# Another order of the dense steps on three engines in the two hop stages of a graph kernel

## The chip, the cores and the metric

The program runs on one core of a Trainium2 chip. The metric is the device time of one execution in microseconds (us); lower is better. The engines have short names in all rows: PE is TensorE (PEld its weight loads), DVE is VectorE, ACT is ScalarE, POOL is GpSimd (it issues the indirect gathers), SP is SyncE (it issues the plain DMA transfers; its queue is SPq in the rows).

## The reference, cut to what matters

The program computes four graph layers over 100000 nodes with 32 features and 25000 edges. Each layer normalises its input, and adds its own output to it. The change touches what is done for the nodes without an edge while the third layer's messages are passed along. In the reference these nodes are not told apart; they go through the same lines:

```python
h = jnp.maximum(_layernorm(x, axis=-1), 0.0)
x = x + _L2_gnn_ref(h, edge_index)      # three hops, then acc / 4: a node without edges keeps h / 4
h = jnp.maximum(_layernorm(x, axis=-1), 0.0)
x = x + _L3_gnn_ref(h, edge_index, edge_attr_16, ...)
# _L3 for a node without edges: relu(concat([h, 0]) @ w2a + b2a) @ w2b + b2b
```

So for every node there is: add the earlier layer's result, layer norm, relu, add a quarter of that, layer norm, relu, a small two-layer perceptron, add. In the kernel these are the *dense steps*. They cover all nodes; nodes with edges are written again later.

## The kernel before, in words

The program is a row of stages with a barrier between them. Two of them, `hop_gather` for the hops 1 and 2, are the place of the change; they last from about 3238 to 3601 us and from about 3613 to 3969 us of the span. Each walks over 50 *blocks*. For a block POOL issues four gathers (`gx`), DVE multiplies (`hm`), PE transposes it (`pm`), DVE runs a scan and adds it to `MSG`, PE transposes back (`pr`), ACT copies (`ag`), and SP stores. The ring of gathered blocks is four deep.

Between the steps of the blocks lie the dense steps. There are 50 *items* of 2000 nodes, laid out 128 x 500. An item goes through stages numbered 0 to 16, and a *slot* t runs on every engine all stages that are due at it: stage k of item i is due at slot t = 3i + k. So three successive slots make one *period*, in which each stage runs once, for some item; six or so items are in work. There are 164 slots, 82 to a hop, spread evenly over the 50 blocks: one or two slots to a block. Within a slot each engine takes its stages in the order in which its function (`dense_tensor`, `dense_scalar`, `dense_vector`) lists them; engines meet only through semaphores. No engine skips an instruction that waits.

The stages of one item, by the names that the rows show:

- 0 (SP): load `yi` (from yf) and `xi` (from x0f); in rows both are `basis`. The load of item i waits until stage 2 of item i-2 has read the buffers.
- y3 (ACT): scale and shift `yi`; stage 2 in this kernel. x1 (stage 2, DVE): add `xi`.
- cen1 (stage 3, PE): centre, a 128x500 product; then sq1 and rl1 (ACT): its square and its relu.
- var1 (stage 4, PE): four small products, the variance, out 125x4 each; then inverse 1 (DVE: `ve`, `rc`) and root 1 (ACT: `rt`).
- sd1 (stage 5, PE): four transposes that spread the root; then on DVE h1 and x2.
- cen2, sq2, rl2 (stage 7), var2, inverse 2, root 2 (stage 8), sd2 and h2 (stage 9): the second layer norm in the same way.
- pa and ga (stage 11), pb and gb (stage 12): the two halves of the hidden layer, each a product (`pab`) and a relu; both products use one PSUM tile.
- o (stage 13): two products into `po` on PE, then the addition on DVE (`o`).
- ot (stage 15): four transposes into `po`, then a copy by ACT; stage 16 (SP) stores it. SP waits for that copy before it goes on to the next load.

In a period, slot A holds the stages 3, 9, 12, 15; slot B the stages 4, 7, 13; slot C the stages 2, 5, 8, 11. (In rows cen1 and cen2 are both `cen`; the line tells them apart, as `HDW` is one big tile that holds x, h, sq, rl and ga.) All numbers are float32.

Of the kernel before, what the change touches and what calls it, by code (L numbers as in the profile page):

```python
# [23 lines left out]
ACT, ALU, AX = mybir.ActivationFunctionType, mybir.AluOpType, mybir.AxisListType  # L24

N, F, E = 100000, 32, 25000
P, Q = 128, 4
# [7 lines left out]
NB = N // Q // BLOCKS  # L35
NP = NB // 4
# [22 lines left out]
def after(e, sem, n):  # L59

    if not isinstance(n, int) or n > 0:
        e.wait_ge(sem, n)
# [1324 lines left out]
def due(t, stage):  # L1387

    i, r = divmod(t - stage, 3)
    return i if r == 0 and 0 <= i < BLOCKS else None  # L1390
# [33 lines left out]
def five(t):  # L1424

    return t[:, 0:NB].rearrange("p (n c) -> p n c", c=NP)
# [19 lines left out]
def dense_variance(e, g, d, l, i):  # L1446

    s = d["s"]
    e.wait_ge(s[f"rl{l}"], i + 1)
    e.wait_ge(s[f"sq{l}"], i + 1)  # L1450
    for n in range(4):
        mm = e.matmul(d[f"cen{l}"][0:NP, n * Q:(n + 1) * Q], d[f"sq{l}"][:, n, :], g["mean"][:, 0:P:F], start=True, stop=True)  # L1452
    mm.then_inc(s[f"var{l}"], 1)


def dense_spread(e, g, d, l, i):

    s = d["s"]
    e.wait_ge(s[f"rt{l}"], i + 1)
    for n in range(4):  # L1460
        mm = e.transpose(d["sd"][:, n * NP:(n + 1) * NP], d[f"rt{l}"][:, n * Q:(n + 1) * Q, :], g["ident"][0:NP, 0:NP])
    mm.then_inc(s[f"sd{l}"], 1)


def dense_inverse(e, g, d, l, i):

    s = d["s"]
    e.wait_ge(s[f"var{l}"], i + 1)
    e.tensor_scalar(d[f"ve{l}"][:, :], d[f"cen{l}"][0:NP, 0:4 * Q], LN_EPS, None, ALU.add).then_inc(s[f"ve{l}"], 1)
    e.wait_ge(s[f"ve{l}"], i + 1)  # L1470
    after(e, s[f"rt{l}"], i)
    e.reciprocal(d[f"rc{l}"][:, :], d[f"ve{l}"][:, :]).then_inc(s[f"rc{l}"], 1)


def dense_root(e, g, d, l, i):

    s = d["s"]
    e.wait_ge(s[f"rc{l}"], i + 1)
    after(e, s[f"sd{l}"], i)
    e.activation(d[f"rt{l}"][:, :, :], bc(d[f"rc{l}"][:, :], F), ACT.Sqrt).then_inc(s[f"rt{l}"], 1)  # L1480


def dense_tensor(e, g, d, t):

    s, BD = d["s"], g["BD"]
    i = due(t, 4)
    if i is not None:
        dense_variance(e, g, d, 1, i)
    i = due(t, 8)
    if i is not None:  # L1490
        dense_variance(e, g, d, 2, i)
    i = due(t, 15)
    if i is not None:
        e.wait_ge(s["o2"], i + 1)
        for n in range(4):
            mm = e.transpose(d["po"][0:NP, n * P:(n + 1) * P], d["o"][:, n, :], g["ident"])
        mm.then_inc(s["ot"], 1)
    i = due(t, 13)
    if i is not None:
        e.wait_ge(s["ga"], i + 1)  # L1500
        e.wait_ge(s["gb"], i + 1)
        after(e, s["oc"], i)
        e.matmul(d["po"][:, 0:NB], BD["w2bA"], d["ga"], start=True, stop=False)
        e.matmul(d["po"][:, 0:NB], BD["w2bB"], d["gb"], start=False, stop=True).then_inc(s["o"], 1)
    i = due(t, 12)
    if i is not None:
        e.wait_ge(s["ga"], i + 1)
        e.matmul(d["pab"][:, 0:NB], BD["w2aB"], d["h2"][i % 2], start=True, stop=True).then_inc(s["pb"], 1)
    i = due(t, 11)
    if i is not None:  # L1510
        e.wait_ge(s["h2"], i + 1)
        after(e, s["gb"], i)
        e.matmul(d["pab"][:, 0:NB], BD["w2aA"], d["h2"][i % 2], start=True, stop=True).then_inc(s["pa"], 1)
    i = due(t, 9)
    if i is not None:
        e.wait_ge(s["h1"], min(i + 2, BLOCKS))
        dense_spread(e, g, d, 2, i)
    i = due(t, 7)
    if i is not None:
        e.wait_ge(s["x2"], i + 1)  # L1520
        after(e, s["ve2"], i)
        e.matmul(d["cen2"][:, 0:NB], g["centre"], d["x"][i % 3], start=True, stop=True).then_inc(s["cen2"], 1)
    i = due(t, 5)
    if i is not None:
        after(e, s["h2"], i - 1)
        dense_spread(e, g, d, 1, i)
    i = due(t, 3)
    if i is not None:
        e.wait_ge(s["x1"], i + 1)
        after(e, s["ve1"], i)  # L1530
        e.matmul(d["cen1"][:, 0:NB], g["centre"], d["y"], start=True, stop=True).then_inc(s["cen1"], 1)


def dense_scalar(e, g, d, t):

    s, V = d["s"], g["V"]
    i = due(t, 15)
    if i is not None:
        k = i % 2
        e.wait_ge(s["ot"], i + 1)  # L1540
        after(e, s[f"oo{k}"], 16 * (i // 2))
        e.copy(d["ot"][:, k].rearrange("p q n f -> p n q f"), d["po"][0:NP, :].rearrange("p (n q f) -> p n q f", q=Q, f=F)).then_inc(s["oc"], 1)
    i = due(t, 12)
    if i is not None:
        e.wait_ge(s["pb"], i + 1)
        after(e, s["o"], i)
        e.activation(d["gb"], five(d["pab"]), ACT.Relu, bias=V["b2aB"]).then_inc(s["gb"], 1)
    i = due(t, 11)
    if i is not None:
        e.wait_ge(s["pa"], i + 1)  # L1550
        after(e, s["o"], i)
        e.activation(d["ga"], five(d["pab"]), ACT.Relu, bias=V["b2aA"]).then_inc(s["ga"], 1)
    i = due(t, 8)
    if i is not None:
        dense_root(e, g, d, 2, i)
    i = due(t, 4)
    if i is not None:
        dense_root(e, g, d, 1, i)
    i = due(t, 7)
    if i is not None:  # L1560
        e.wait_ge(s["cen2"], i + 1)
        after(e, s["var2"], i)
        e.activation(d["sq2"], five(d["cen2"]), ACT.Square).then_inc(s["sq2"], 1)
        after(e, s["h2"], i)
        e.activation(d["rl2"], five(d["cen2"]), ACT.Relu).then_inc(s["rl2"], 1)  # L1565
    i = due(t, 3)
    if i is not None:
        e.wait_ge(s["cen1"], i + 1)
        after(e, s["var1"], i)
        e.activation(d["sq1"], five(d["cen1"]), ACT.Square).then_inc(s["sq1"], 1)  # L1570
        after(e, s["h1"], i)
        e.activation(d["rl1"], five(d["cen1"]), ACT.Relu).then_inc(s["rl1"], 1)
    i = due(t, 2)
    if i is not None:
        k = i % 2
        e.wait_ge(s[f"yi{k}"], 16 * (i // 2 + 1))
        e.activation(d["yi"][k], d["yi"][k], ACT.Identity, bias=V["c3"], scale=V["a3"]).then_inc(s["y3"], 1)


def dense_vector(e, g, d, t):  # L1580

    s, V = d["s"], g["V"]
    i = due(t, 4)
    if i is not None:
        dense_inverse(e, g, d, 1, i)
    i = due(t, 8)
    if i is not None:
        dense_inverse(e, g, d, 2, i)
    i = due(t, 13)
    if i is not None:  # L1590
        e.wait_ge(s["o"], i + 1)
        after(e, s["ot"], i)
        e.scalar_tensor_tensor(d["o"], five(d["po"]), V["b2b"], d["x"][i % 3], ALU.add, ALU.add).then_inc(s["o2"], 1)
    i = due(t, 9)
    if i is not None:
        e.wait_ge(s["sd2"], i + 1)
        e.wait_ge(s["rl2"], i + 1)
        after(e, s["pb"], i - 1)
        e.tensor_tensor(d["h2"][i % 2], five(d["sd"]), d["rl2"], ALU.mult).then_inc(s["h2"], 1)
    i = due(t, 5)  # L1600
    if i is not None:
        e.wait_ge(s["sd1"], i + 1)
        e.wait_ge(s["rl1"], i + 1)
        after(e, s["x2"], i)
        e.tensor_tensor(d["h1"], five(d["sd"]), d["rl1"], ALU.mult).then_inc(s["h1"], 1)
        e.wait_ge(s["h1"], i + 1)
        after(e, s["o2"], i - 2)
        after(e, s["cen2"], i - 2)
        e.scalar_tensor_tensor(d["x"][i % 3], d["h1"], 0.25, d["y"], ALU.mult, ALU.add).then_inc(s["x2"], 1)
    i = due(t, 2)  # L1610
    if i is not None:
        k = i % 2
        e.wait_ge(s["y3"], i + 1)
        e.wait_ge(s[f"xi{k}"], 16 * (i // 2 + 1))
        after(e, s["x2"], i)
        after(e, s["cen1"], i)
        e.tensor_tensor(d["y"], d["xi"][k].rearrange("p (n c) -> p n c", c=NP), d["yi"][k].rearrange("p (n c) -> p n c", c=NP), ALU.add).then_inc(s["x1"], 1)


def run_rows(runs, i):  # L1620
# [601 lines left out]
```

## Time and profile before

| what | us |
|---|---|
| median of three runs (lowest, highest) | 4595.85 (4595.06, 4601.27) |
| the profiled execution, its own time | 4562.76 |
| its span, first to last instruction | 4560.9 |
| PE, DVE, ACT, POOL busy over the span | 2839.7, 3024.6, 1498.5, 2652.8 |
| mean granted TensorE clock (1 is 2.4 GHz, 0.5 is 1.2 GHz) | 0.811 |

The profiled execution is 33 us shorter than the median of the runs that were timed without a profile. Differences within one profile are therefore carried over to the median, not the absolute times. A measurement of this kernel can tell a difference from none at about 0.2%, 9 us.

### The profile page before, as it was taken

The page shows a single profiled execution, that of the slowest core. Times are in us where ns is not written, and L with a number is a line of the kernel's source. Part 1 is how long each engine was busy: PE and PEld are TensorE (multiplying, and loading weights), DVE is VectorE, ACT ScalarE, POOL GpSimd, SP SyncE. Part 2 cuts the span into 40 slices and gives each one's busy share as a digit, 9 for nine tenths or more (in the row PEclk, how much of TensorE's full clock was granted, in tenths as well). Part 3 has the DMA queues.
Part 4 walks back from the last instruction along what each step waited for, and adds up shares of the span by engine and source line. Part 5 has one row for each costly group of instructions (what it writes and reads, how often), then busy time and mean ns, then how long its engine had stood idle before and what let it go on. Part 6 is the DMA issues. An engine that isn't in the chain of part 4 may idle for free. (4 is left out here: it accounts for less than half of the span.)

```text
span 4560.9 us, 48313 instructions
## 1 busy us (share of the span) xinstructions
PE 2839.7 (62%) x12009; PEld 1683.3 (37%) x12009; DVE 3024.6 (66%) x7349; ACT 1498.5 (33%) x3259; POOL 2652.8 (58%) x2658
## 2 busy tenths in 40 slices
PE   1655454545467764777647777456488778677753
PEld 0444442222223233232333333333244444356643
DVE  2767675666689998999878888656344344467521
ACT  1555553333322222333223332223244344323221
POOL 4788876777711126555566656756455355477476
PEclk9655665677789998999989999655599788889877
DMA  7333332444422212444224442599696566589300
GB/s 187 54 50 49 47 50 46 101 106 102 100 70 64 68 50 38 66 67 66 50 39 71 71 68 49 42 63 63 64 86 80 54 72 80 53 37 37 17 11 10
DMA packets 371110, 284.97 MB, mean 62 GB/s; under 512 B 127330, under 2 KB 369924, under 8 KB 370151
## 3 DMA queue, kind: packets, MB, share of 16 engines
q0 software_dynamic: 92896, 35.52, 26.5%
q1 hardware_dynamic: 275678, 229.23, 17.5%
q10 hardware_dynamic: 2264, 17.12, 1.1%
q8 instruction: 106, 1.74, 0.2%
q14 instruction: 166, 1.36, 0.1%
HBM read 165.54 MB, written 132.81 MB: 65 GB/s over the span
## 5 line engine op out<-in xcount | busy, mean ns | idle before, releaser
L202 POOL DMA_INDIRECT gx<-runs,ptrI x800 | 759.7, 950 | 498.1 <-issue 215.5
L1143 PE MATMUL py<-Wl,TT 128*128 128x512 f32 x1200 | 625.7, 625 | 30.0 <-DVE prod L1233 30.0
L1090 POOL TENSOR_TENSOR zv<-zv,yz 128x500 f32<-128x500 f32 x150 | 186.9, 1246 | 613.5 <-DVE zv L1220 491.0
L189 POOL DMA_INDIRECT gx<-runs,ptrI x400 | 383.5, 959 | 140.7 <-issue 94.1
L1233 DVE TENSOR_TENSOR prod<-py,cf 128x512 f32<-128x512 f32 x600 | 409.2, 682 | 22.8 <-PE py L1143 19.3
L1242 DVE TENSOR_REDUCE msg<-prod 128x32 f32<-128x512 f32 x600 | 408.0, 680 | 20.5
L681 POOL DMA_INDIRECT table<-av,ai x200 | 324.7, 1623 | 113.2 <-issue 57.3
L1143 PEld LDWEIGHTS py<-Wl,TT 128*128 128x128 f32 x1200 | 206.5, 201 | 238.9 <-ACT TT L1177 95.2
L1177 ACT COPY TT<-ptt 128x512 f32<-128x512 f32 x150 | 87.9, 586 | 538.5 <-PE ptt L1134 538.5
L297 POOL DMA_INDIRECT HDW<-in_x,inI x200 | 205.4, 1027 | 92.2 <-issue 60.1
L2032 POOL DMA_INDIRECT out_x<-ot,outI x200 | 194.7, 974 | 104.7 <-ACT ot L2087 55.6
L174 DVE RECIPROCAL sd<-sd 128x256 f32<-128x256 f32 (+1 forms) x150 | 222.3, 1482 | 47.8 <-ACT sd L111 47.4
L727 PE MATMUL ps<-MSG,G 100*128 100x257 bf16 (+2 forms) x1200 | 206.9, 352 | 65.4 <-ACT found L773 64.6
L915 POOL DMA_INDIRECT gx<-table,srcI x200 | 189.5, 947 | 79.2 <-issue 66.5
L915 POOL DMA_INDIRECT gx<-table,dstI x200 | 189.4, 947 | 61.0 <-issue 61.0
L174 DVE RECIPROCAL sdz<-sdz 128x500 f32<-128x500 f32 x50 | 163.6, 3273 | 84.3 <-ACT sdz L111 84.2
L712 PE MATMUL pe<-mw,S 128*128 128x96 bf16 x800 | 72.8, 279 | 207.4 <-DVE mw L865 207.4
L96 PE MATMUL cen<-x,consts 128*128 128x256 f32 (+1 forms) x300 | 127.9, 521 | 102.0 <-DVE x L1738 95.3
L727 PEld LDWEIGHTS ps<-MSG,G 100*128 100x128 bf16 x1200 | 138.9, 132 | 113.5 <-issue 76.5
L1452 PE MATMUL cen<-consts,HDW 128*125 128x4 f32 x800 | 110.9, 262 | 105.0 <-ACT HDW L1565 50.8
L1134 PE MATMUL ptt<-consts,T 128*128 128x128 f32 x600 | 101.0, 292 | 109.1 <-DVE T L1216 109.1
L1317 POOL TENSOR_TENSOR HDW<-v,HDW 128x256 f32<-128x256 f32 x150 | 111.0, 740 | 88.7 <-DVE v L1339 70.5
(390 smaller groups left out, 7468.0 us busy)
## 6 DMA issues: line engine op xcount, KB each, us to landing
yz<-yf SPq DMA_DIRECT2D x150, 250.0 KB, 2.9
yf<-zv SPq DMA_DIRECT2D x150, 250.0 KB, 2.4
runs<-ag SPq DMA_DIRECT2D x300, 64.0 KB, 1.7
gx<-runs,ptrI POOLq DMA_INDIRECT x1200, 5.9
row<-srcflat SPq DMA_DIRECT2D x200, 64.0 KB
xi<-xsd SPq DMA_DIRECT2D x100, 128.0 KB, 11.1
table<-in_x ACTq DMA_DIRECT2D x1, 12500.0 KB, 44.2
tb<-table SPq DMA_DIRECT2D x50, 250.0 KB
```

What stands on the lines that cost most here:

```text
L174: dve.reciprocal(t["rs"], t["sd"]).then_inc(s["rs" + n], 1)
L189: e.indirect_dma_start(dst[:, k, q, :], None, src, index_column(table, i, q)).then_inc(s[f"got{k}"], 16)
L202: e.indirect_dma_start(dst[:, r, q, :], None, src, index_column(table, i, q)).then_inc(s[f"got{r}"], 16)
L297: e.indirect_dma_start(g["gx0"][:, r, q, :], None, g["a"]["x"], index_column(g["inI"], i, q)).then_inc(g["gotx"][r], 16)
L681: e.indirect_dma_start(g["table"], bass.IndirectOffsetOnAxis(ap=ai[:, k, q:q + 1], axis=0), av[:, k, q, :], None, compute_op=ALU.add).then ...
L727: mm = e.matmul(out[:, lo:hi], G[:, k, h, q * P:(q + 1) * P], g["TAB"][:, h, c0:c0 + hi - lo], start=(h == 0 and w == 0), stop=(h == 1 and ...
L915: e.indirect_dma_start(gx[:, k, w, q, :], None, g["table"], index_column(table, i, q)).then_inc(s[f"got{k}"], 16)
L1090: e.tensor_tensor(zv[:, k], zv[:, k], yz[:, k], ALU.add).then_inc(s["zy"], 1)
L1143: e.matmul(py[bank[q]][:, :], TT[:, k, q, :], Wl[:, :, :], start=True, stop=True).then_inc(s["y"], 1)
L1233: e.tensor_tensor(prod[:, q % 2], py[bank[q]][:, :].rearrange("p (f k) -> p f k", f=F), bc_first(cf[:, k, q].rearrange("p a b -> p (a b)") ...
L1242: e.tensor_reduce(msg[:, q, :], prod[:, q % 2], AX.X, ALU.add).then_inc(s["red"], 1)
L2032: e.indirect_dma_start(g["out"], index_column(g["outI"], i, q), ot[:, i % RING, q, :], None, bounds_check=N - 1, oob_is_err=False).then_in ...
```

## The change

No instruction is added or taken away; the same instructions stand in another order on PE, ACT and DVE. Two stage numbers change: y3 is due at stage 1 instead of 2 (slot B instead of C, one slot earlier) and is first there, and DVE's addition o at stage 14 instead of 13 (slot C instead of B, one slot later).

```diff
 def dense_tensor(e, g, d, t):
-    i = due(t, 4)      dense_variance(e, g, d, 1, i)
-    i = due(t, 8)      dense_variance(e, g, d, 2, i)
-    i = due(t, 15)     transposes of o into po
+    i = due(t, 12)     product pb
     i = due(t, 13)     two products into po
-    i = due(t, 12)     product pb
     i = due(t, 11)     product pa
+    i = due(t, 4)      dense_variance(e, g, d, 1, i)
+    i = due(t, 5)      dense_spread(e, g, d, 1, i)
+    i = due(t, 8)      dense_variance(e, g, d, 2, i)
     i = due(t, 9)      dense_spread(e, g, d, 2, i)
+    i = due(t, 15)     transposes of o into po
     i = due(t, 7)      product cen2
-    i = due(t, 5)      dense_spread(e, g, d, 1, i)
     i = due(t, 3)      product cen1
 def dense_scalar(e, g, d, t):
     (ot 15, gb 12, ga 11)
+    i = due(t, 1)      y3
     (root 8, root 4, square and relu 7, square and relu 3)
-    i = due(t, 2)      y3
 def dense_vector(e, g, d, t):
-    i = due(t, 4)      dense_inverse(e, g, d, 1, i)
-    i = due(t, 8)      dense_inverse(e, g, d, 2, i)
-    i = due(t, 13)     o
+    i = due(t, 14)     o
     (h2 9, h1 and x2 5, x1 2)
+    i = due(t, 4)      dense_inverse(e, g, d, 1, i)
+    i = due(t, 8)      dense_inverse(e, g, d, 2, i)
```

(The bodies are shortened here to their names; they are as in the listing above.)

PE, one period of hop 1, from the variance in slot B to cen1 in slot A. Before (L1452 the variances, L1503 and L1504 the products into `po`, L1522 cen2, L1513 pa, L1508 pb, L1461 the spreads sd1 and sd2, L1496 the transposes of o, L1531 cen1; L1851 and L1855 belong to the blocks):

```order
L1452 MATMUL cen<-consts,HDW 125x4 x4
L1503 MATMUL po<-HDW,bds 128x500
L1504 MATMUL po<-gb,bds 128x500
L1522 MATMUL cen<-HDW,consts 128x500
L1851 MATMUL pm<-consts,hm 128x128
L1855 MATMUL pr<-consts,scans 128x128
L1452 MATMUL cen<-consts,HDW 125x4 x4
L1513 MATMUL pab<-HDW,bds 128x500
L1461 MATMUL sd<-consts,rt 128x125 x4
L1496 MATMUL po<-consts,o 125x128 x4
L1508 MATMUL pab<-HDW,bds 128x500
L1461 MATMUL sd<-consts,rt 128x125 x4
```

PE at the same place in the changed kernel, where the lines have moved (L1495 and L1496 are now the products into `po`, L1526 cen2, L1501 pa, L1489 pb, L1520 the transposes of o):

```order
L1495 MATMUL po<-HDW,bds 128x500
L1496 MATMUL po<-gb,bds 128x500
L1452 MATMUL cen<-consts,HDW 125x4 x4
L1526 MATMUL cen<-HDW,consts 128x500
L1851 MATMUL pm<-consts,hm 128x128
L1855 MATMUL pr<-consts,scans 128x128
L1501 MATMUL pab<-HDW,bds 128x500
L1461 MATMUL sd<-consts,rt 128x125 x4
L1452 MATMUL cen<-consts,HDW 125x4 x4
L1489 MATMUL pab<-HDW,bds 128x500
L1461 MATMUL sd<-consts,rt 128x125 x4
L1520 MATMUL po<-consts,o 125x128 x4
```

In slot B the two products into `po` moved ahead of var1; in slot C pa and sd1 moved ahead of var2; in slot A the transposes of o moved behind pb and sd2.

DVE, slots B and C of the same period, before (L1469 and L1472 an inverse, L1593 o, L1605 h1, L1609 x2, L1617 x1):

```order
L1469 TENSOR_SCALAR ve<-cen 125x16
L1472 RECIPROCAL rc<-ve 125x16
L1593 SCALAR_TENSOR_TENSOR o<-po,vecs,HDW 128x500
L1469 TENSOR_SCALAR ve<-cen 125x16
L1472 RECIPROCAL rc<-ve 125x16
L1605 TENSOR_TENSOR HDW<-sd,HDW 128x4x125
L1609 SCALAR_TENSOR_TENSOR HDW<-HDW 128x4x125
L1617 TENSOR_TENSOR HDW<-basis 128x4x125
```

DVE there in the changed kernel (L1587 o, L1599 h1, L1603 x2, L1611 x1):

```order
L1469 TENSOR_SCALAR ve<-cen 125x16
L1472 RECIPROCAL rc<-ve 125x16
L1587 SCALAR_TENSOR_TENSOR o<-po,vecs,HDW 128x500
L1599 TENSOR_TENSOR HDW<-sd,HDW 128x4x125
L1603 SCALAR_TENSOR_TENSOR HDW<-HDW 128x4x125
L1611 TENSOR_TENSOR HDW<-basis 128x4x125
L1469 TENSOR_SCALAR ve<-cen 125x16
L1472 RECIPROCAL rc<-ve 125x16
```

Inverse 2 moved behind x1; o stands at the same place among these, but is now part of slot C.

## Rows read from the trace of the kernel before

**Rows 1.** cen1, steady stretches: window, us, PE and PEld busy (instructions), PEclk, DMA share, GB/s.

```profile
3300.80:3597.40 296.60, 24.86 (x47) 6.90 (x47) 0.90 0.73 78
3633.20:3932.10 298.90, 24.76 (x44) 6.71 (x44) 0.87 0.67 73
```

**Rows 2.** Two single periods, all of PE; columns as above, without PEld.

```profile
3425.70:3437.60 11.90, 9.36 (x45) 1.00 0.82 89
3451.10:3464.60 13.50, 11.18 (x44) 0.87 0.54 76
```

**Rows 3.** Timeline of PE over one period: start us, us, instruction [idle before <-releaser].

```profile
3413.93 1.01 PE L1531 MATMUL cen<-HDW,consts 128*128 128x500 f32 x2
3416.10 1.04 PE L1452 MATMUL cen<-consts,HDW 128*125 128x4 f32 x8 [1.16 <-ACT HDW L1572]
3416.99 1.08 PE L1503 MATMUL po<-HDW,bds 128*128 128x500 f32 x2
...
3418.75 1.00 PE L1522 MATMUL cen<-HDW,consts 128*128 128x500 f32 x2
...
3420.91 1.03 PE L1452 MATMUL cen<-consts,HDW 128*125 128x4 f32 x8 [0.94 <-ACT HDW L1565]
3421.81 1.08 PE L1513 MATMUL pab<-HDW,bds 128*128 128x500 f32 x2
3422.73 0.59 PE L1461 MATMUL sd<-consts,rt 125*128 125x125 f32 x4
3423.16 0.28 PE L1851 MATMUL pm<-consts,hm 128*128 128x128 f32 x1
...
3425.69 0.69 PE L1531 MATMUL cen<-HDW,consts 128*128 128x500 f32 x1 [0.44 <-DVE HDW L1617]
```

**Rows 4.** Timeline of DVE in the same period.

```profile
3421.99 0.17 DVE L1469 TENSOR_SCALAR ve<-cen 125x16 f32<-125x16 f32 x1 [1.38 <-PE cen L1452]
3422.19 0.25 DVE L1472 RECIPROCAL rc<-ve 125x16 f32<-125x16 f32 x1
3423.36 0.68 DVE L1605 TENSOR_TENSOR HDW<-sd,HDW 128x500 f32<-128x500 f32 x1 [0.91 <-PE sd L1461]
3424.07 0.68 DVE L1609 SCALAR_TENSOR_TENSOR HDW<-HDW 128x500 f32<-128x500 f32 x1
3424.95 0.68 DVE L1617 TENSOR_TENSOR HDW<-basis 128x500 f32<-128x500 f32 x1 [0.20 <-ACT basis L1577]
3425.55 0.29 DVE L1866 TENSOR_TENSOR hm<-gx,norm 128x128 f32<-128x128 f32 x1
```

**Rows 5.** Timeline of ACT in the same period.

```profile
3414.97 0.59 ACT L1570 ACTIVATE HDW<-cen 128x500 f32<-128x500 f32 x1 [0.59 <-PE cen L1531]
3415.46 0.58 ACT L1572 ACTIVATE HDW<-cen 128x500 f32<-128x500 f32 x1
...
3419.79 0.59 ACT L1563 ACTIVATE HDW<-cen 128x500 f32<-128x500 f32 x1 [1.49 <-PE cen L1522]
3420.28 0.58 ACT L1565 ACTIVATE HDW<-cen 128x500 f32<-128x500 f32 x1
...
3424.86 0.59 ACT L1542 COPY ot<-po 125x512 f32<-125x512 f32 x1
3425.34 0.69 ACT L1547 ACTIVATE gb<-pab,vecs 128x500 f32<-128x500 f32 x1
```

**Rows 6.** Groups by line, 3240 to 3980 us: busy us, mean ns, idle before.

```profile
L1480 ACT ACTIVATE rt<-rc 125x512 f32<-125x512 f32 x100 | 62.3, 623 | 109.4 <-DVE rc L1472 109.4
```

**Rows 7.** SP's queue: issue of a load of yf.

```profile
3427.96 0.55 SPq L1437 DMA_DIRECT2D basis<-yf  x1
```

**Rows 8.** Landing of the dense loads, both hops (min, median, max).

```profile
DMA to landing us min/median/max: 4.1/6.6/23.5
```

**Rows 9.** DMA issues between 3320 and 3400 us: KB, median us to landing.

```profile
basis<-yf SPq DMA_DIRECT2D x6, 250.0 KB, 12.8
```

**Rows 10.** Waits between 3240 and 3980 us: total, times, longest.

```profile
ACT basis L1577 <- DMA basis<-yf: 28.5, 3, 19.3
```

More of the change, by code:

```diff
@@ L1485, in dense_tensor @@
     s, BD = d["s"], g["BD"]
-    i = due(t, 4)
+    i = due(t, 12)
     if i is not None:
[L1488 to L1497, printed above, removed]
+        e.wait_ge(s["ga"], i + 1)
+        e.matmul(d["pab"][:, 0:NB], BD["w2aB"], d["h2"][i % 2], start=True, stop=True).then_inc(s["pb"], 1)
     i = due(t, 13)
@@ L1504, in dense_tensor @@
         e.matmul(d["po"][:, 0:NB], BD["w2bB"], d["gb"], start=False, stop=True).then_inc(s["o"], 1)
[L1505 to L1508, printed above, removed]
     i = due(t, 11)
@@ L1513, in dense_tensor @@
         e.matmul(d["pab"][:, 0:NB], BD["w2aA"], d["h2"][i % 2], start=True, stop=True).then_inc(s["pa"], 1)
+    i = due(t, 4)
+    if i is not None:
+        dense_variance(e, g, d, 1, i)
+    i = due(t, 5)
+    if i is not None:
+        after(e, s["h2"], i - 1)
+        dense_spread(e, g, d, 1, i)
+    i = due(t, 8)
+    if i is not None:
+        dense_variance(e, g, d, 2, i)
     i = due(t, 9)
@@ L1517, in dense_tensor @@
         dense_spread(e, g, d, 2, i)
+    i = due(t, 15)
+    if i is not None:
+        e.wait_ge(s["o2"], i + 1)
+        for n in range(4):
+            mm = e.transpose(d["po"][0:NP, n * P:(n + 1) * P], d["o"][:, n, :], g["ident"])
+        mm.then_inc(s["ot"], 1)
     i = due(t, 7)
@@ L1522, in dense_tensor @@
         e.matmul(d["cen2"][:, 0:NB], g["centre"], d["x"][i % 3], start=True, stop=True).then_inc(s["cen2"], 1)
[L1523 to L1526, printed above, removed]
     i = due(t, 3)
@@ L1552, in dense_scalar @@
         e.activation(d["ga"], five(d["pab"]), ACT.Relu, bias=V["b2aA"]).then_inc(s["ga"], 1)
+    i = due(t, 1)
+    if i is not None:
+        k = i % 2
+        e.wait_ge(s[f"yi{k}"], 16 * (i // 2 + 1))
+        e.activation(d["yi"][k], d["yi"][k], ACT.Identity, bias=V["c3"], scale=V["a3"]).then_inc(s["y3"], 1)
     i = due(t, 8)
@@ L1572, in dense_scalar @@
         e.activation(d["rl1"], five(d["cen1"]), ACT.Relu).then_inc(s["rl1"], 1)
[L1573 to L1577, printed above, removed]
 def dense_vector(e, g, d, t):
     s, V = d["s"], g["V"]
[L1583 to L1589, printed above, removed]
+    i = due(t, 14)
     if i is not None:
@@ L1617, in dense_vector @@
         e.tensor_tensor(d["y"], d["xi"][k].rearrange("p (n c) -> p n c", c=NP), d["yi"][k].rearrange("p (n c) -> p n c", c=NP), ALU.add).then_inc(s["x1"], 1)
+    i = due(t, 4)
+    if i is not None:
+        dense_inverse(e, g, d, 1, i)
+    i = due(t, 8)
+    if i is not None:
+        dense_inverse(e, g, d, 2, i)
 def run_rows(runs, i):
```

## The prediction

> **What bounds the kernel now.** Only the two hop stages run changed code, and barriers stand around them, so I read nothing else. The first view is the windows of cen1, which runs once a period [rows 1]. A product is two instructions, so 47 and 44 of them are 23 and 22 whole products: 45 periods in 296.6 + 298.9 = 595.5 us, 13.23 us each. The remainder of the hop stages is the filling of the pipeline, the steps of the last blocks and the ends of the hops; I take it as unchanged.
>
> The second view is the timeline of PE, DVE and ACT over one period, 3413.93 to 3425.69 us [rows 3 to 5]. No engine is busy throughout. What the reader is to see is a single ring of waits that goes once through everything. Starts of the instructions, each minus the one before: cen1 to sq1 1.04, to rl1 0.49, to var1 0.64, to the products into po 0.89, to cen2 1.76, to sq2 1.04, to rl2 0.49, to var2 0.63, to pa 0.90, to sd1 0.92, to h1 0.63, to x2 0.71, to x1 0.88, to the next cen1 0.74. The sum is 11.76 us, which is the distance of the two cen1. So nothing else bounds this period: PE waits 1.16 us for rl1, 0.94 us for rl2 and 0.44 us for x1 [rows 3], since var1, var2 and cen1 stand in its order ahead of large products whose inputs lie ready.
>
> The third view is the clock. A period in which the granted clock is 1.00 lasts about 11.9 us; one at a mean of 0.87 lasts 13.5 [rows 2]. 0.87 means that about a quarter of it was granted 1.2 GHz instead of 2.4. The whole stretches have 0.90 and 0.87 [rows 1]. So of 13.23 us, 11.76 are the ring, some 0.2 are late loads (28.5 us of waits for yf, of which 19.3 fall in one wait and so some 9 are left for the 45 periods [rows 10]), and the rest, 1.27, I put down to the lower clock.
>
> **The change, part by part.** Nothing is added, so the price is that of a new ring. I follow it with the durations of [rows 3 to 6].
>
> *Slot B.* The products into po no longer wait behind var1, and so not for sq1 and rl1; they wait for gb. var1 follows them, when rl1 has long ended. Then cen2. po to var1 costs 1.76 (as po to cen2 in [rows 3]), var1 to cen2 0.89 (as var1 to po).
>
> *Slot C.* pa follows cen2 at once: 0.88, half of the 1.76 for two products. pa to sd1 0.92, sd1 to h1 0.63, h1 to x2 0.71, x2 to x1 0.88. var2 now runs behind sd1, while DVE does h1, x2 and x1; its wait for rl2 is covered. But inverse 2 stands behind x1: x1 to ve 0.60 (the instruction behind x1 in [rows 4] starts 0.60 after it), ve to rc 0.20, rc to root 2 its own 0.25 and a hand-over of 0.06 (rl1 ends at 3416.04, var1 starts at 3416.10).
>
> *Slot A.* pb is ready and runs early. sd2 waits for root 2: 0.62 [rows 6] + 0.06. The transposes of o stand behind sd2: 0.43 (four transposes, sd1 to the next instruction). ACT's copy ot follows them by 0.63 (no clean row; four transposes before h1 take that. Bounds: 0.43, when nothing else is in the way, and 0.90, the small products to the next; I take 0.63, being the same kind). gb stands behind ot on ACT: 0.48 [rows 5]. gb ends 0.69 later, and 0.06 after that the next po starts. That closes the ring: DVE's inverse 2 and ACT's ot and gb are new members, sq1, rl1, sq2, rl2 have left it.
>
> Sum: 1.76 + 0.89 + 0.88 + 0.92 + 0.63 + 0.71 + 0.88 + 0.60 + 0.20 + 0.31 + 0.68 + 0.43 + 0.63 + 0.48 + 0.75 = 10.75 us. A block's two transposes (pm, pr) take 0.22 us and fall between cen2 and pa in 50 of 82 cases, where they are now on the ring: 0.13 more, 10.88 us. In all, 0.88 us less than the old ring at the same clock.
>
> *o one slot later.* DVE's old wait for po (inside slot B) is gone. o runs 0.74 us behind inverse 1, while PE is still in cen2 and pa (1.80 us): covered. If it weren't, h1 would be late by up to 0.74 us.
>
> *y3 one slot earlier.* ACT has the time in slot B, as root 1 waits for inverse 1 there. But y3 needs the load of yf. SP issues that after the copy ot of a period earlier: 3.10 us after ot's start [rows 5, 7]. From y3's start it is 0.79 to root 1, 0.68 to sd1, then 0.63 + 0.71 + 0.88 + 0.60 + 0.20 + 0.31 + 0.68 + 0.43 + 0.63 to the second ot after the first: 6.54. So two periods can't be shorter than 3.10 + 6.54 + the landing time = 9.64 + L. At the median of 6.6 [rows 8] that is 8.1 us a period: hidden. It takes over from 10.88 us when L exceeds 12.1. In one stretch of 80 us the median is 12.8 [rows 9], which gives 11.2 us.
>
> *The clock.* PE waits less: at full clock it was busy for 9.36 of 11.90 us, a share of 0.79 [rows 2]; the same work in 10.88 us is 0.86. The waits for rl1 and rl2, each followed by the small variance products, were two long stretches with little work; in the new order one such place is left, the wait for root 2. Bounds of what the clock costs a period: 0 and the present 1.27. I take half, 0.6, as one place of two remains.
>
> The clock is where a rule of the Trainium skill can be weighed. First the row: at a PE that waits as before, the clock is 1.00 in one period and 0.87 in another [rows 2]. The page "TensorE: Matmul & The Clock Gate", section "HAM oscillation — how this bites in real kernels", says that a matmul loop with a recurring wait falls back to half clock every time around, and that a loop nest without the waits stays warm. By the trace alone the period would be 11.5 to 12.2; if the rule held to the letter here, the clock term would vanish, as in the second rival.
>
> So I expect 10.88 + 0.6 + 0.3 (late loads: the present 0.2, and a little more as the pace rises) = 11.8 us a period against 13.23. Times 45: 64 us. Against the profiled execution, 4562.8 - 64 = 4499 us; against the median, 4595.85 - 64 = **4532 us**. Own range of this case: 0.3 us a period to either side, 4518 to 4546.
>
> **The rivals.**
>
> *The clock stays as bad.* The lower clock still costs 1.27: the transposes and cen1 now follow a wait for root 2 of more than 1 us, so there is still a thin stretch in each period. Period 10.88 + 1.27 + 0.3 = 12.45 us, 35 us gained, 4561 us. For it: the new wait; against it: fewer waits in all.
>
> *The clock stays full.* Period 10.88 + 0.3 = 11.2, 91 us gained, 4504 us. For it: some periods at full clock with more waiting than the new order has [rows 2].
>
> *Nothing gained: another bound near 13 us.* Transfers: at a shorter period gathers and loads come closer. Against it: in the period of 11.9 us the DMA share was 0.82, with no wait [rows 2]; but in the first hop it is 0.73 at 12.9 us already [rows 1]. 4590 us.
>
> *Slower: late loads through y3.* y3 stands now ahead of root 1, sq2 and rl2 on ACT, and a late yf stops all of them, where before root 2 and the squares were past. The ring through the load is (9.64 + L) / 2: it decides from L = 16.8 us, where it equals 13.23. L was up to 23.5 [rows 8], but the median is 6.6. If a faster pace drove the typical landing to 18.5 us, the period would be 14.1, 39 us lost: 4635 us. The Trainium skill's page "DMA: Bandwidth & Descriptors", section "Issuing engines are not separate DMA queues", speaks for it: transfers of all issuing engines interleave on the same 16 DMA engines, so faster gathers by POOL slow SP's loads. The trace agrees in kind: 12.8 us of landing in one stretch, 6.6 over all [rows 8, 9].
>
> **How the numbers follow.** Chances: my forecast 0.50, clock as bad 0.18, clock full 0.14, nothing gained 0.07, late loads 0.11 (which holds also other ways to lose that I don't see). 4532 us is the likeliest. The range takes in the first three cases with the tails of their unknowns (0.4 us a period is 18 us): 4486 to 4585 us. Faster by over 0.2% (9 us, under 4587): 0.82; within: 0.07; slower: 0.11.
>
> **What would show it.** In the changed profile cen1 should come every 11 to 12.5 us in the steady stretches, and with a clock of 1.00 every 10.9. PE's waits for rl1 and rl2 ahead of the variances should be gone, as should DVE's wait for po ahead of o. New waits: PE's sd2 for root 2, of about 1.6 us, and po for gb, of about 0.6. Root 2 should follow x1 by 1.1 us. The mean granted clock in the hops should be above 0.90. It is wrong if ACT's y3 waits for yf in many periods, if the clock falls below 0.85 there, or if DVE waits for gathers in the steady stretch.

## The result: faster by 0.65%, less than half of the gain that was forecast

| kernel | median us (lowest, highest), runs |
|---|---|
| before, same chip | 4600.02 (4584.01, 4618.95), 8 |
| changed | 4571.5 (4559.92, 4577.57), 8 |
| ratio, 95% interval | 0.9935 (0.9918, 0.9951) |

The gain is 28.5 us where 64 were forecast. Of the two profiled executions the changed one is even the longer (4566.74 us, span 4564.9, against 4562.76 and 4560.9), because unchanged stages took longer in it, 26 us ahead of the hops and 8 behind them. The hops have to be compared by themselves. A DVE instruction that opens the first end of a hop and the same one in the last (timeline of DVE; start, duration, operation, in brackets the wait ahead of it) enclose the two hop stages. Before:

```profile
3229.35 0.06 DVE L220 MEMSET carry<- 128x2 f32 x1 [5.81 <-PEq L139]
3971.82 0.06 DVE L220 MEMSET carry<- 128x2 f32 x1 [7.16 <-PEq L139]
```

After:

```profile
3255.46 0.06 DVE L220 MEMSET carry<- 128x2 f32 x1 [5.81 <-PEq L139]
3967.92 0.06 DVE L220 MEMSET carry<- 128x2 f32 x1 [7.57 <-PEq L139]
```

That is 742.5 us before and 712.5 after: 30.0 us, close to the measured 28.5. This agreement is in part luck, as the two traces stand under unlike conditions. The profiled execution of the kernel before is shorter than all eight of its runs in the table. In the traces of the later runs, the stages ahead of the hops (up to the first of the two instructions) take 3219 to 3231 us and those behind (from the second on) 588 to 589 on two chips where the kernel before needs 4548 to 4550 us, and 3252 to 3262 and 598 to 599 on one where it needs 4600 to 4612. The trace before (3229 and 589) is like the former, the changed one (3255 and 597) like the latter; on which chips they were taken is not on record. So a difference between these two traces can hold some of the chip beside the change; the runs that stand on one chip come below. The steady 45 periods, the windows of cen1 that answer to [rows 1] (length, PE and PEld time of that line, granted clock, DMA share, GB/s):

```profile
3325.10:3615.90 290.80, 29.21 (x46) 9.17 (x47) 0.90 0.83 80
3654.60:3924.60 270.00, 26.32 (x44) 7.97 (x45) 0.92 0.86 81
```

They take 560.8 us, 12.46 a period against 13.23. Forecast was 11.8. But this mean describes hardly any period: 39 of the 45 are under 14 us, with a mean of 11.34, and six are longer. Single periods of the changed kernel (windows with all work of PE):

```profile
3347.56:3378.36 30.80, 12.08 (x47) 0.67 0.72 67
3714.53:3725.50 10.97, 8.73 (x45) 1.00 0.67 95
3725.50:3736.47 10.97, 8.96 (x47) 1.00 0.89 93
```

18 of the 45 lie between 10.74 and 10.97 us, on the forecast ring (10.75, with the two transposes of a block 10.97). One of them, by the timeline of PE:

```profile
3714.53 1.00 PE L1531 MATMUL cen<-HDW,consts 128*128 128x500 f32 x2
3715.99 1.08 PE L1495 MATMUL po<-HDW,bds 128*128 128x500 f32 x2 [0.46 <-ACT gb L1547]
3716.91 1.00 PE L1496 MATMUL po<-gb,bds 128*128 128x500 f32 x2
3717.74 0.93 PE L1452 MATMUL cen<-consts,HDW 128*125 128x4 f32 x8
3718.54 1.09 PE L1526 MATMUL cen<-HDW,consts 128*128 128x500 f32 x2
3719.46 0.27 PE L1851 MATMUL pm<-consts,hm 128*128 128x128 f32 x1
3719.57 0.27 PE L1855 MATMUL pr<-consts,MSG 128*128 128x128 f32 x1
3719.68 1.00 PE L1501 MATMUL pab<-HDW,bds 128*128 128x500 f32 x2
3720.52 0.59 PE L1461 MATMUL sd<-consts,rt 125*128 125x125 f32 x4
3720.95 0.94 PE L1452 MATMUL cen<-consts,HDW 128*125 128x4 f32 x8
3721.74 1.08 PE L1489 MATMUL pab<-HDW,bds 128*128 128x500 f32 x2
3724.61 0.62 PE L1461 MATMUL sd<-consts,rt 125*128 125x125 f32 x4 [1.78 <-ACT rt L1480]
3725.06 0.60 PE L1520 MATMUL po<-consts,o 128*125 128x128 f32 x4
3725.50 1.00 PE L1531 MATMUL cen<-HDW,consts 128*128 128x500 f32 x2
```

The three waits of [rows 3] are gone; the two new ones stand where they were expected, for gb (0.46) and for root 2 (1.78). x1 and root 2 in the same period (timelines of DVE and ACT):

```profile
3722.75 0.68 DVE L1611 TENSOR_TENSOR HDW<-basis 128x500 f32<-128x500 f32 x1 [0.20 <-DVE HDW L1603]
...
3723.83 0.63 ACT L1480 ACTIVATE rt<-rc 125x512 f32<-125x512 f32 x1 [2.30 <-DVE rc L1472]
```

The other end is the period of 30.80 us. ACT stops at y3 (L1557). The timeline there, of ACT, of SP's queue and of POOL:

```profile
3370.51 0.80 ACT L1557 ACTIVATE basis<-basis,vecs 128x500 f32<-128x500 f32 x1 [20.47 <-DMA basis<-yf]
...
3338.68 2.40 SPq L1437 DMA_DIRECT2D basis<-yf  x1
3341.12 7.47 SPq L1438 DMA_DIRECT2D basis<-x0f  x1
3348.63 2.44 SPq L1824 DMA_DIRECT2D runs<-ag  x1
3351.12 5.65 SPq L1443 DMA_DIRECT2D out_x<-ot  x1
3357.11 12.81 SPq L1824 DMA_DIRECT2D runs<-ag  x1
3369.98 0.56 SPq L1437 DMA_DIRECT2D basis<-yf  x1
3370.58 0.43 SPq L1438 DMA_DIRECT2D basis<-x0f  x1
...
3376.14 0.94 POOL L202 DMA_INDIRECT gx<-runs,ptrI  x1 [20.11 <-DVE hm L1866]
```

The load of yf is issued at 3338.68 and y3 can start 31.8 us later. SP's own issues, 0.43 and 0.56 us for the two loads behind the stall, are held for up to 12.81. What the 16 DMA engines did meanwhile (DMA view, 3342 to 3366 us: queue, packets, MB, share of the engines' time; then the landing time of one load):

```profile
q0 software_dynamic: 494, 0.25, 80.5%
q1 hardware_dynamic: 1029, 0.84, 11.8%
basis<-x0f SPq DMA_DIRECT2D x1, 250.0 KB, 30.0
```

q0 carries POOL's gathers. They held 80.5% of the engines; the plain transfers of SP got 11.8%. POOL issued its last gather at 3355.10 and then stood still; from 3356.5 to 3368 us the gathers already in flight went on holding 75.6%. The period ends as the gathers run out, since POOL waits for hm, hm stands on DVE behind the stalled dense steps, and so the ring of gathers drains and lets the load through. The Trainium skill's page "DMA: Bandwidth & Descriptors", section "Issuing engines are not separate DMA queues", says that transfers of all issuing engines interleave on the same 16 engines; these rows agree.

The waits over the hops (waited for; total us, times, longest), and the landing of the dense loads, yf and x0f (issue to landing):

```profile
ACT basis L1557 <- DMA basis<-yf: 100.2, 20, 20.5
PE sd L1461 <- ACT rt L1480: 121.6, 57, 18.5
POOL gx L202 <- DVE hm L1866: 144.5, 52, 20.1
DMA to landing us min/median/max: 3.6/10.3/31.8
```

y3's waits, 28.5 us in [rows 10], are 100.2; the landing time went from a median of 6.6 to 10.3, its maximum from 23.5 to 31.8 [rows 8]. Not all of this belongs to the change: on the two faster chips of the later runs, waits and median are 36.9 and 6.2 us in a kernel that keeps the old pace (e2 below), 52.8 and 8.6 in the changed one (r13). In the steady windows, one after the other, y3 waits like this:

```profile
ACT basis L1557 <- DMA basis<-yf: 42.7, 8, 20.5
ACT basis L1557 <- DMA basis<-yf: 38.2, 11, 15.6
```

Each of the six long periods (30.80, 25.40, 16.97, 16.21, 14.58 and 14.53 us) has such a wait in it, of 20.5, 15.6, 6.1, 5.9, 4.4 and 4.4 us.

### The profile page after: what moved, and what is told of

Read it like the earlier page. It is cut to its first block and busy times, and to the rows that moved or that the text cites. A ratio compares the mean times of both kernels' runs of the same rounds, so it can differ in the third digit from the quotient of the medians.

```text
span 4564.9 us, 48313 instructions
## 1 busy us (share of the span) xinstructions
PE 2822.9 (62%) x12009; PEld 1685.8 (37%) x12009; DVE 3015.4 (66%) x7349; ACT 1491.9 (33%) x3259; POOL 2654.6 (58%) x2658
## 5 line engine op out<-in xcount | busy, mean ns | idle before, releaser
L1143 PE MATMUL py<-Wl,TT 128*128 128x512 f32 x1200 | 637.0, 635 | 30.4 <-DVE prod L1233 30.4
L96 PE MATMUL cen<-x,consts 128*128 128x256 f32 (+1 forms) x300 | 127.4, 519 | 104.9 <-DVE x L1738 98.2
L174 DVE RECIPROCAL sde<-sde 128x256 f32<-128x256 f32 x50 | 87.4, 1748 | 117.8 <-ACT sde L111 117.8
## 6 DMA issues: line engine op xcount, KB each, us to landing
xi<-xsd SPq DMA_DIRECT2D x100, 128.0 KB, 11.8
```

The lines of the kernel that those rows point to most:

```text
L174: dve.reciprocal(t["rs"], t["sd"]).then_inc(s["rs" + n], 1)
L1143: e.matmul(py[bank[q]][:, :], TT[:, k, q, :], Wl[:, :, :], start=True, stop=True).then_inc(s["y"], 1)
```

## The experiments

They ran on three chips, on which the kernel before measured 4547.5 to 4611.9 us; so ratios are compared, or runs that stand in one table. The second and the last table are of one chip, taken at two times. "Period" is the mean of the steady 45 in the profiled execution.

**First theory: y3's place.** y3 now stands ahead of the roots and squares; put back behind them it should harm less. The rival: loads are late wherever they are awaited.

| run | us | before | ratio (95%) | period | waits for yf: us, times |
|---|---|---|---|---|---|
| e1_y3_late | 4496.48 | 4550.19 | 0.9879 (0.9860, 0.9898) | 11.80 | 42.8, 5 |
| e2_y3_alone | 4551.5 | 4550.19 | 1.0004 (0.9993, 1.0016) | 12.93 | 36.9, 4 |
| e3_no_yf | 4487.1 | 4550.19 | 0.9866 (0.9847, 0.9885) | 11.65 | none |
| e4_load_early | 4515.05 | 4550.19 | 0.9926 (0.9911, 0.9942) | 12.13 | 21.6, 3 |

e1, the changed kernel with y3 back in slot C:

```diff
 def dense_scalar(e, g, d, t):
-    i = due(t, 1)      y3      (first in slot B)
+    i = due(t, 2)      y3      (ahead of ga in slot C)
```

> Theory 1 (late loads): the ring of 10.9 us is right, and the time that is missing, about 35 us, went into y3's waits for yf (81 us of waits in the steady stretches), because y3 stands one slot earlier, ahead of root 1, while the landing rose from 6.6 to 10.3 us. This kernel is the changed one with y3 back at stage 2, ahead of ga in slot C, where x1 needs it some 2.9 us later than root 1 did. The short waits (2 to 6 us each, some 45 us in all) should shrink to under 15 us, the two long ones of 15 to 20 us stay: 25 to 30 us faster than the changed kernel, ratio to before 0.986 to 0.989. Theory 2 (the transfers are full): loads and gathers can't keep a pace of 10.9 us wherever y3 stands; the wait turns up before x1 or before hm, ratio 0.992 to 0.995 as in the changed kernel.

e2, the kernel before with y3 alone moved:

```diff
 def dense_scalar(e, g, d, t):
+    i = due(t, 1)      y3      (first in slot B)
     (root 8, root 4, squares and relus)
-    i = due(t, 2)      y3
```

> The kernel before with y3 alone moved to stage 1, in front of root 2 and root 1; no other row moves. Theory 1: at the old pace the median landing of 6.6 us leaves room, so only the congested stretches pay (landing 12.8 and more): 0 to 15 us of new waits, ratio 1.000 to 1.003. Theory 2 says the same, since the pace is the old one. A third reading, that y3's 0.8 us at this place on ScalarE costs by itself, would give 0.3 us or more in each of 50 periods: ratio above 1.003.

e3, the changed kernel without the loads of yf:

```diff
-        e.dma_start(d["yi"][k], g["yf"][i + 3 * BLOCKS]).then_inc(s[f"yi{k}"], 16)
 ...
-        e.wait_ge(s[f"yi{k}"], 16 * (i // 2 + 1))
+        after(e, s["x1"], i - 1)
```

> The changed kernel without the loads of yf: y3 works on whatever lies in its buffer and waits for no load; xi is loaded as before. This leaves out reading the third layer's result for these nodes. Theory 1: the 81 us of waits are gone and DMA has a third less of dense traffic, so the steady periods are 10.8 to 11.3 us, 45 times 1.2 to 1.6 us less than the changed kernel's 12.46: 55 to 70 us faster than it, ratio to before 0.978 to 0.982. Theory 2: gathers hold the pace above 12 us even so, ratio above 0.990.

e4, the changed kernel with both loads issued three slots earlier:

```diff
 def dense_sync(e, g, d, t):
-    i = due(t, 0)
+    for i in (0, 1) if t == 0 else (due(t + 3, 0),):
```

> The changed kernel with the loads of an item issued three slots earlier in SyncE's order, so that they wait for x1 alone and no longer stand behind the store that waits for ot: about 3 us earlier at least, and further where SyncE was held in a store. Theory 1: waits for yf fall from 81 us to under 30, 25 to 40 us faster than the changed kernel, ratio to before 0.984 to 0.989. Theory 2: earlier issue only lengthens the queue, the landing grows by what was won, ratio 0.992 to 0.995.

y3's move costs nothing in the old order (e2). In the new one e1's ratio looks better than the recorded 0.9935, but on another chip; only a run of the changed kernel beside it could tell (below). Without yf (e3 leaves out reading it, so y3 works on whatever lies in its buffer) the other load still landed in a median of 9.5 us, 11.1 in the first steady window, and DVE waited for it, 20.7 us in 3. Issued earlier, the loads hardly stopped y3 in the steady stretch, and the kernel gained no more; e4 is 18.6 us slower than e1 on the same chip. The wait had moved to the stores, as the waits of e4 show.

```profile
ACT ag L1841 <- DMA runs<-ag: 59.6, 16, 16.5
ACT basis L1558 <- DMA basis<-yf: 21.6, 3, 19.3
```

ACT's copy `ag` now waits until a store has left its buffer; in the changed kernel that is 12.5 us in 4. So the shortage is of the DMA engines and not of one transfer.

**Fewer gathers in flight, and TensorE's part alone.**

| run | us | before | ratio (95%) | period |
|---|---|---|---|---|
| e8_three_ahead | 4575.39 | 4611.94 | 0.9919 (0.9902, 0.9935) | 12.20 |
| e9_late_three | 4572.83 | 4611.94 | 0.9921 (0.9906, 0.9937) | 12.21 |
| e10_pe_only | 4585.73 | 4611.94 | 0.9943 (0.9929, 0.9958) | 12.62 |
| e11_pe_three | 4587.53 | 4611.94 | 0.9943 (0.9927, 0.9958) | 12.23 |

e8, the changed kernel with gathers for at most three blocks in flight instead of four:

```diff
             for i in range(BLOCKS):
+                after(e, s["hm"], i - 2)
                 gather_ring(e, s, i, g["ptrI"], src, gx, s["hm"])
```

> The changed kernel with the gathers kept at most three blocks ahead instead of four (one more wait of GpSimd for hm; the ring itself is unchanged). It tests what fills the transfers: without yf the landing of xi stayed at 9.9 us, so the queue seems to be the gathers'. Theory 1 with the gathers as the cause: fewer gathers outstanding, so the landing of yf falls from 10 to 7 or 8 us and the two long stalls of 15 to 20 us shrink; 20 to 40 us faster than the changed kernel, ratio to before 0.985 to 0.989. If the loads wait for their own bandwidth or for SyncE's order, nothing changes: 0.992 to 0.995. If three ahead is too few, hm waits for gathers and it is slower: above 0.996.

e9 has the edits of e1 and e8 together.

> Both mends together: y3 at stage 2 ahead of ga, and gathers at most three blocks ahead. If the long stalls that are left in the kernel with the late y3 (four periods of 14 to 23 us, some 28 us in all) come from gathers run ahead, about half of them go: ratio 0.982 to 0.986. If not: 0.987 to 0.990, as with the late y3 alone.

e10 is the kernel before with the changed `dense_tensor` alone; ACT and DVE keep the old order (e11: with the line of e8 too).

```diff
 def dense_tensor(e, g, d, t):      as in the changed kernel
 def dense_scalar(e, g, d, t):      as before
 def dense_vector(e, g, d, t):      as before
```

> Only TensorE's part of the change; ScalarE and VectorE keep the order of the kernel before (o at stage 13, y3 at stage 2 behind root 2, inverse 2 ahead of h1). The ring by the same rows: po 1.76, var1 to ve 1.07, 0.20, 0.31, root 1 to sq2 0.62, 0.49, rl2 to var2 0.64, 1.07, 0.20, rc to h1 0.28, 0.71, 0.88, x1 to cen1 0.74, cen1 to po 0.84: 9.8 us against 10.9 of the whole change. If only the ring counted: 45 times 1.1 us better than the kernel with the late y3. Theory 1: loads have their old slack, so most of that shows: ratio 0.978 to 0.985. Theory 2 (transfers full at about 11 us a period): the period stays at 11 to 11.7 us and hm or y3 wait: ratio 0.986 to 0.990.

> TensorE's part alone, with gathers at most three blocks ahead. If gathers run ahead are what fills the transfers, 10 to 20 us better than without: ratio 0.975 to 0.982. If at a period of 9.9 us three blocks (16 us) don't cover a gather's issue and landing, hm waits in the steady stretch and it is no better or slower: 0.982 to 0.990.

Three blocks ahead change nothing that can be measured in the time (e11 beside e10; the changed kernel itself has no run in this table), and y3's place nothing again (e9 beside e8). TensorE's part alone is the clearest case: 21 of its 45 periods are 9.55 to 9.67 us, a full microsecond shorter than the undisturbed ones of the whole change, and still it gains no more, since nine periods of 15 to 31 us stand between them. A shorter ring is given back to the transfers. Landing of the dense loads in e10:

```profile
DMA to landing us min/median/max: 4.2/11.3/33.2
```

**Half the gathers.** The test of the transfers as such: two of a block's four gathers are left out. In one table with the changed kernel and e1 once more (r13 and r14, no new edit):

| run | us | before | ratio (95%) | period |
|---|---|---|---|---|
| r13_changed_again | 4498.01 | 4547.53 | 0.9894 (0.9879, 0.9909) | 11.77 |
| r14_late_again | 4498.53 | 4547.53 | 0.9897 (0.9881, 0.9912) | 11.73 |
| e15_half_gathers | 4449.92 | 4547.53 | 0.9786 (0.9773, 0.9800) | 11.18 |
| e16_pe_half | 4376.77 | 4547.53 | 0.9627 (0.9614, 0.9640) | 9.67 |

> The changed kernel once more, to stand on one chip beside the next three, as the kernels of different calls ran on different chips. Both theories: ratio to before 0.992 to 0.995.

> The changed kernel with y3 at stage 2 ahead of ga, once more. Theory 1 (late loads at y3's place): again 20 to 30 us better than the changed kernel, ratio 0.986 to 0.990. If the 0.9879 of the first time was that chip's faster transfers (the same kernel with gathers three ahead gave 0.9921 on another chip), then 0.991 to 0.994.

e15 is the changed kernel, e16 e10's, each with this:

```diff
-                gather_ring(e, s, i, g["ptrI"], src, gx, s["hm"])
+                after(e, s["hm"], i - RING + 1)
+                for q in range(2):      (of 4; the other half of gx is set to zero once)
+                    e.indirect_dma_start(gx[:, i % RING, q, :], ...)
```

> The changed kernel with two of the four gathers of each block left out in the hop stages (the other half of the block's messages is zero); the order on all engines stays. It tells whose transfers make yf late. Theory: the gathers hold the DMA engines, so with half of them yf lands in 4 to 7 us, y3 hardly waits, and the steady periods are 10.8 to 11.2 us; with the shorter start of each hop some 65 to 80 us better than the changed kernel, ratio 0.976 to 0.980. Rival: the loads and stores fill their own queue and SyncE's order; then waits for yf stay above 40 us and the ratio above 0.987.

> TensorE's part of the change alone (ring 9.6 us in its clean periods, but 12.6 on average), with half of the gathers left out as in the run before. Theory: with the transfers free the ring shows, 9.6 to 10.2 us in nearly every period: 140 to 165 us better than the kernel before, ratio 0.964 to 0.971, and better than the whole change with half the gathers. Rival: the average stays above 11.5 us, ratio above 0.980.

r14 is r13: the first theory has fallen. e15 is 48 us faster than r13, and its period 0.59 us shorter: every steady one lies between 10.74 and 11.75 us, and y3 waits for yf only once, 19.1 us at the start of a hop. Its windows of cen1, the gathers' queue in the first of them, and the landing of the dense loads:

```profile
3277.90:3535.20 257.30, 29.20 (x47) 8.63 (x48) 0.96 0.36 83
3567.90:3813.90 246.00, 27.25 (x44) 8.07 (x45) 0.96 0.38 83
q0 software_dynamic: 2432, 1.25, 9.5%
DMA to landing us min/median/max: 2.9/5.3/10.3
```

The same queue of the changed kernel on this chip (r13) in its first window:

```profile
q0 software_dynamic: 5111, 2.62, 57.9%
```

A DMA share of 0.36 in place of r13's 0.82, at a higher pace. Half the gathers are also half of POOL's instructions; but x1 takes DVE 0.68 us in both, and in the stall shown above POOL had long stopped issuing, so it is the transfers that hold the loads up. And e16, TensorE's part with half the gathers, runs on its own ring all the time, at full clock:

```profile
3284.20:3505.90 221.70, 25.44 (x46) 6.83 (x46) 1.00 0.45 98
3538.30:3751.60 213.30, 24.85 (x45) 6.60 (x45) 1.00 0.47 96
```

**Two blocks ahead.** Is it the number of gathers in flight or their rate? And is there a full version that gains?

| run | us | before | ratio (95%) | period |
|---|---|---|---|---|
| e12_two_ahead | 4535.88 | 4600.42 | 0.9862 (0.9841, 0.9883) | 11.66 |
| e17_pe_two | 4540.1 | 4600.42 | 0.9869 (0.9849, 0.9889) | 11.62 |
| r18_pe_again | 4575.98 | 4600.42 | 0.9948 (0.9931, 0.9965) | 12.47 |

e12 is the changed kernel, e17 e10's, with this line; r18 is e10 again.

```diff
             for i in range(BLOCKS):
+                after(e, s["hm"], i - 1)
                 gather_ring(e, s, i, g["ptrI"], src, gx, s["hm"])
```

> The changed kernel with the gathers at most two blocks ahead instead of four: up to eight gathers outstanding, the same number per period. With half of the gathers a packet took 0.19 us instead of 0.50, so either the rate or the number in flight makes them slow. If the number in flight does: packets under 0.35 us, yf lands in under 7 us, steady periods of 11.2 to 11.6 us, 5 to 25 us better than the changed kernel has been (0.9894 on a chip of 4548 us, 0.9935 on one of 4600 us), ratio 0.984 to 0.989. If the rate does: no better, 0.989 to 0.995. If two blocks don't cover a gather's way: hm waits in the steady stretch, above 0.995.

> TensorE's part alone (ring 9.6 us) with the gathers two blocks ahead. If the number in flight makes the transfers slow: steady average of 10.5 to 11.5 us, ratio 0.978 to 0.986. If the rate does: 12 us or more on average as without it, ratio 0.990 to 0.997, with waits of hm for gathers in place of waits for yf.

> TensorE's part alone once more, on the same chip as the two others; it was 0.9943 on a chip of 4612 us. If chips differ in their transfers as they did for the whole change (0.9935 and 0.9894): 0.985 to 0.992 on a fast chip, 0.993 to 0.996 on a slow one.

One line is worth 36 us beside r18 (4575.98 to 4540.1), a direct comparison on one chip. For the whole change it is a comparison of ratios: 0.9862 with the line, 0.9919 with three blocks ahead (e8, the same chip), 0.9935 without a line (the recorded run). The interval of e12 is apart from both. It overlaps a little with that of r13 (0.9894, 0.9879 to 0.9909), on a chip where the waits are shorter anyway. The line was not tried in the old order, so no run tells whether it needs the reordering. Waits over the hops, and landing of the dense loads, of e12:

```profile
ACT basis L1557 <- DMA basis<-yf: 19.7, 3, 19.2
DVE hm L1867 <- DMA gx<-runs,ptrI: 151.4, 64, 15.9
DMA to landing us min/median/max: 4.0/8.3/13.2
```

The waits for yf shrink to the one at a start. In their place DVE waits for gathers, 69.2 us in 46 waits of at most 4.5 us in the steady windows, a mean of 1.5 (in the changed kernel 1.7 us in one wait): many short waits instead of a few of 20 us. Two steps of that expectation missed: the loads land in 8.3 us and not under 7, and a gather's packet (the mean over all packets of that queue, small ones too) still takes 0.617 x 271.1 x 16 / 5172 = 0.52 us, as against 0.605 x 290.8 x 16 / 5155 = 0.55 with four ahead. The number in flight decides who waits, and for how long; it doesn't make the gathers lighter.

Not all ranges set beforehand held. e9, e10, e11 and r13 came out outside of every one (e10 and e11, 0.9943, far behind), and e16 gained a little more than its best; e3, e8 and e17 fell between two.

## Why the prediction was wrong, by its steps

- *The ring of 10.75, 10.88 with the blocks' transposes: right.* 18 periods at 10.74 to 10.97. x1 to root 2 took 1.08 (forecast 1.1), the wait for root 2 1.78 (1.6), that for gb 0.46 (0.6). DVE's wait for po ahead of o, 98.2 us in 48 before, is 8.8 us in 3.
- *The clock, 0.6 a period: somewhat too much.* The 39 periods under 14 us of the changed kernel average 11.34, which is 0.46 above the ring of 10.88, short waits for loads included. With half the gathers the same order takes 11.18 (e15, another chip), 0.30 above it, at a clock of 0.96. Over all the clock of the changed kernel is 0.90 and 0.92, since it falls in the long stalls: in the period of 30.80, PE stood for 18.48 us and then worked at 0.50 up to the period's end. The rival that the clock stays as bad gave 12.45, nearly the 12.46 measured; the number fits by luck, as the extra time stands mostly in six periods and not in each. The Trainium skill's page "TensorE: Matmul & The Clock Gate", section "HAM oscillation — how this bites in real kernels", has a matmul loop that waits for a transfer in each turn fall back to the lower clock every time around. The trace agrees for the stall of 20 us; the wait of 1.78 us for root 2 recurs too, but stands in periods granted 1.00. The prediction said that by this rule the clock term would vanish; that doesn't follow, since its own new order kept a wait in each period.
- *Late loads, "0.3 (late loads: the present 0.2, and a little more as the pace rises)": the step that failed.* In the changed trace alone, the six long periods, each with a wait of y3 for yf in it, hold 118.5 us; at 11.34 each they would be 68.1. So late loads cost 50.4 us, 1.12 a period in place of 0.3. 45 x (1.12 - 0.3) = 37 us, of which the smaller clock term gives 45 x (0.6 - 0.46) = 6 back. The balance of about 30 is what the 45 periods lack of their 64 (they gained 45 x 0.77 = 35 on the old trace). On the chip of r13 the same sum gives 0.51 (three periods over 14 us, 56.9 in all; the others 11.25): still above 0.3, and less than half of 1.12. The sign that the prediction had named for itself, y3 waiting for yf in many periods, is there: 19 waits, 80.9 us, in the steady windows.
- *Why it failed.* The formula for the ring through the load holds as a bound: two periods can't be shorter than 9.64 + L, and with L = 31.8 that is 41.4; the period of 30.80 and the one ahead of it, 10.75, are 41.55. The five other long periods, each with the one ahead of it, lie 1.7 to 4.0 us above it. But L was put in as the median at the old pace, 6.6. A mean over few long stalls doesn't follow from a median; and L depends on the pace that it was to limit. The prediction knew the mechanism as a rival for more loss, and gave it only "a little more" in the sum.
- *y3 one slot earlier, taken as hidden: right as to the place.* e2, e9 beside e8, and r14 beside r13 show no price of it. The wait was met elsewhere when it was kept from y3: at x1 (e3) or at the stores (e4).
- *The rest of the hops unchanged:* 742.5 - 595.5 = 147.0 us before, 712.5 - 560.8 = 151.7 after, 5 us longer. *Differences carried from one trace to the median:* 30.0 and 28.5, but with a trace like that of a faster chip. The hops took 742.5 us there and 728.2 in e2, which runs as long as the kernel before (ratio 1.0004).

What is shown: gathers hold the engines in the stall, half of them remove the waits, two blocks ahead remove the long ones. What stays open: the forecast 11.8 a period was met on the chip of r13 (11.77) and not in the recorded run (12.46). There too it was met in part by luck, with 0.37 above the ring where 0.6 stood for the clock, and 0.51 of late loads where 0.3 stood; and the gain was 49.5 us, not 64. The kernel before is faster there too, 4548 against 4600 us; why was not tried. A hint: in the last 975 to 991 us ahead of the hops, which no edit touches, the gathers hold 33.4% of the engines in r13 and 35.6% in the changed trace, with 12800 packets in both; that is 0.334 x 975.2 x 16 / 12800 = 0.41 us a packet and 0.356 x 991.1 x 16 / 12800 = 0.44.

## What to carry to other kernels

When a change shortens a ring of compute, price its transfers anew at the pace that it is to have, and with the longest landing times of the trace rather than the median: here, from a share of 0.73 on, more than half of the forecast gain went into waits in the recorded run. Then look at what is issued far ahead: gathers that run four blocks ahead took the engines from the load that everything waited for, and in TensorE's part one wait that holds them to two blocks was worth 36 us, more than the 28.5 of the whole reordering. And split a change into its engines: TensorE's part alone had a ring of 9.6 us, the whole change one of 10.75.

## What had not been expected of the hardware

- A gather's packet, in the mean over its queue, took 0.579 x 269.1 x 16 / 5111 = 0.49 us of a DMA engine in the changed kernel (r13) and 0.095 x 257.3 x 16 / 2432 = 0.16 us in e15, which issues half as many on the same chip: their share of the engines fell from 57.9% to 9.5%, not to a half. No run shows why.
- A plain issue by SP, 0.43 to 0.56 us in a calm stretch, was held up to 12.81 us while the gathers had 80.5% of the engines, so late transfers delay the issue of the next ones too.
- The same kernel gained 0.65% on one chip and 1.06% on another (ratios 0.9935 and 0.9894; the intervals, 0.9918 to 0.9951 and 0.9879 to 0.9909, do not overlap).
